# Turning z two ticks later in the sample bank, and adding the residual three ticks after its projection

## What was changed

`turn_z` stands ten ticks behind the gather in place of eight, so three ticks behind its `mix` in place of one, and it goes to the head of the tick, ahead of `turn_samples`. Its output goes from `y_bank` into the fourth block of columns of `s_bank`. With that, `turn_z` waits for ACT's copy of the samples turned before, `turn_samples` waits for ACT's copy of z, and `taps` waits for the `mix` of the tile before (`s_z`) and no more for ACT's copy of its z (`s_zev`). ACT's copy, the statistics and the store of z follow `turn_z`, since they use the same constant. The residual on DVE stands three ticks behind its projection in place of one. The depthwise steps are spread over ages 2 to 66 of the 75 in place of 2 to 68.

```diff
 N_TH = 3 * NT
-DVE_LAG = 1
+DVE_LAG, SUM_LAG = 1, 3
...
 LAG_DVE, LAG_PE = 1, 3
-LAG_TAPS, LAG_MIX, LAG_TURN = 6, 7, 8
+LAG_TAPS, LAG_MIX, LAG_TURN = 6, 7, 10
...
-    first, end = 2, TICKS - 6
+    first, end = 2, TICKS - 8
...
-assert PRODUCTS[-1][0] + DVE_LAG < TICKS and ATTEND[-1][0] + DVE_LAG < TICKS
+assert PRODUCTS[-1][0] + SUM_LAG < TICKS and ATTEND[-1][0] + DVE_LAG < TICKS
...
                 wait(pe, s_stev, sa.at(N_TH, n))
+
+                t = -(-(n + LAG_PE - LAG_TURN) // 3)
+                wait(pe, s_zev, sa.at(NT, t))
                 bank = s_bank
...
             def taps(sa, t):
                 wait(pe, s_stev, sa.at(N_TH, 3 * t + 3))
-                wait(pe, s_zev, sa.at(NT, t))
+                wait(pe, s_z, sa.at(NT, t))
...
-            def turn_z(sa, t):
+            def turn_z(sa, t, follow):
                 pe.wait_ge(s_z, sa.at(NT, t + 1))
-                pe.transpose(y_bank[0:C, P:2 * P], zt[:, sa.slot(NT, t, 2), :], ident[:, :]).then_inc(s_ztr, 1)
+
+                turned_before = 3 * t + LAG_TURN - LAG_PE
+                wait(pe, s_stev, sa.at(N_TH, turned_before if follow else min(turned_before, N_TH)))
+                wait(pe, s_zev, sa.at(NT, t))
+                pe.transpose(s_bank[0:C, 3 * P:4 * P], zt[:, sa.slot(NT, t, 2), :], ident[:, :]).then_inc(s_ztr, 1)
 
             def iteration(new, old, at, sa, last):
                 for tick in range(TICKS):
+                    im, n = sampling(tick, LAG_TURN, sa, last)
+                    if im is not None and n % 3 == 0:
+                        turn_z(im, n // 3, sa is not None)
                     im, n = sampling(tick, LAG_PE, sa, last)
                     if im is not None:
                         turn_samples(im, n)
                     im, n = sampling(tick, LAG_TAPS, sa, last)
                     if im is not None and n % 3 == 0:
                         taps(im, n // 3)
-                    im, n = sampling(tick, LAG_TURN, sa, last)
-                    if im is not None and n % 3 == 0:
-                        turn_z(im, n // 3)
...
-                act.activation(zc[:, k, a * P:(a + 1) * P], y_bank[0:C, P:2 * P], ACT.Copy).then_inc(s_zev, 1)
+                act.activation(zc[:, k, a * P:(a + 1) * P], s_bank[0:C, 3 * P:4 * P], ACT.Copy).then_inc(s_zev, 1)
...
-                            if st + DVE_LAG == age and name == "project":
+                            if st + SUM_LAG == age and name == "project":
                                 residual(ex, u, c)
```

## The program it belongs to

```python
# layer 0: expand, depthwise 3x3, project, add
h = relu(bn(einsum('oc,bchw->bohw', w1, x)))          # 96 -> 576 channels
h = relu(bn(dwconv3x3(h, wdw)))
x = x + bn(einsum('oc,bchw->bohw', w2, h))            # 576 -> 96: "project" and "residual"

# layer 1: spectral and spatial attention, then a deformable convolution
mag = abs(rfft2(x, norm='ortho'))                     # feeds ca and, with means of x, sa
y = x * ca * sa
magy = abs(rfft2(y, norm='ortho')).mean(1, keepdims=True)
aux = concatenate([y, coord, resize(magy)], 1)
offset, gate, y_base = conv3x3(aux, off), sigmoid(...), conv3x3(y, base)
sampled = grid_sample_taps(y, xx + off_x, yy + off_y) # 9 taps, bilinear
y_def = einsum('bcthw,oct->bohw', sampled, def_w) + def_b
z = (1 - gate) * y_base + gate * y_def
zn = batch_norm(z)                                    # mean and variance over all images
out = relu(zn + x)
```

## The kernel as it stood

| | before |
|---|---|
| median of 3 runs | 12418.48 us |
| lowest and highest | 12406.26 and 12425.34 us |
| the profiled execution | 12418.93 us |
| its span | 12416.8 us |
| PE, PEld busy | 10033.4 us (81%), 7927.5 us (64%) |
| DVE busy | 10395.7 us (84%) |
| ACT, POOL busy | 5401.4 us (44%), 8003.4 us (64%) |
| granted TensorE clock, mean | 0.808 of full speed |

### One profiled run, no edit

One profiled execution on the slowest core, in us unless ns is written; L12 is line 12 of the kernel. 1 busy time (PEld: TensorE's weight loads), 2 busy tenths in 40 slices (PEclk: granted clock), 3 DMA queues, 4 the chain that ended last, 5 costly groups with the idle time before them and its releaser, 6 DMA issues.

```text
span 12416.8 us, 203677 instructions
## 1 busy us (share of the span) xinstructions
PE 10033.4 (81%) x60102; PEld 7927.5 (64%) x60102; DVE 10395.7 (84%) x23311; ACT 5401.4 (44%) x10441; POOL 8003.4 (64%) x7204
## 2 busy tenths in 40 slices
PE   5888888888888888888888888888888888888740
PEld 2576666667666666766666676666677666667630
DVE  7788988988898898889889888988988898897642
ACT  3444444444444444444444444444444444444212
POOL 0166676766777676666767666666766677676750
PEclk7788878888887888888787988878888888888755
DMA  0255555555555555555555555555555555555569
GB/s 20 60 152 155 152 154 150 150 146 153 155 153 154 149 149 146 150 155 151 156 149 148 146 154 154 150 153 147 150 147 152 153 151 155 147 146 157 172 191 293
DMA packets 642169, 1869.67 MB, mean 151 GB/s; under 512 B 148071, under 2 KB 258159, under 8 KB 622582
## 3 DMA queue, kind: packets, MB, share of 16 engines
q0 software_dynamic: 460800, 1416.04, 40.4%
q1 hardware_dynamic: 180220, 439.85, 11.5%
HBM read 1573.36 MB, written 280.77 MB: 149 GB/s over the span
## 4 chain that ended last, share of the span: by engine, by line
PE 43%; DVE 29%; issue 13%; DMA 7%; ACT 5%; POOL 2%; SPq 1%; DVEq 0%; ACTq 0%; POOLq 0%
PE bank L806 17%; DVE gbuf L1296 13%; DVE sums L1164 8%; PE bank L826 7%; PE bank L664 6%; PE bank L818 3%; DMA xb<-x_scratch 2%; PE bank L694 2%; DMA abuf<-sa_scratch 2%; PE bank L653 2%; POOL gbuf L616 2%; PE bank L796 1%; PE bank L651 1%; PE bank L686 1%; PE bank L713 1%
## 5 line engine op out<-in xcount | busy, mean ns | idle before, releaser
L616 POOL DMA_INDIRECT gbuf<-corner_scratch,rowi x7200 | 8003.2, 1112 | 4000.1 <-issue 1979.4
L1296 DVE SCALAR_TENSOR_TENSOR gbuf<-gbuf,wts 128x192 f32<-128x192 f32 (+1 forms) x14400 | 4415.4, 361 | 294.6 <-DMA gbuf<-corner_scratch,rowi 245.0
L1164 DVE SCALAR_TENSOR_TENSOR sums<-hbuf,wdw,sums 128x784 f32<-128x784 f32 x3072 | 3171.7, 1032 | 24.6
L826 PE MATMUL bank<-wd,samp 97*128 97x96 f32 x14400 | 2206.1, 321 | 0.6 <-ACT zc L1057 0.6
L806 PE MATMUL bank<-wc,aux 102*128 102x164 f32 x14400 | 2190.1, 308 | 5.8 <-DMA aux<-freq_scratch 5.8
L806 PEld LDWEIGHTS bank<-wc,aux 102*128 102x128 f32 x14400 | 2089.7, 194 | 144.0 <-issue 77.2
L826 PEld LDWEIGHTS bank<-wd,samp 97*128 97x128 f32 x14400 | 2158.8, 238 | 15.9 <-issue 12.6
L1046 ACT ACTIVATE samp<-bank 96x384 f32<-96x384 f32 x2400 | 1162.8, 484 | 1792.5 <-PE bank L818 1780.1
L818 PE MATMUL bank<-ident,gbuf 128*96 128x128 f32 x7200 | 1476.8, 323 | 264.5 <-ACT samp L1046 134.3
L818 PEld LDWEIGHTS bank<-ident,gbuf 128*96 128x96 f32 x7200 | 964.4, 149 | 723.9 <-issue 485.5
L892 ACT ACTIVATE hbuf<-bank,scb 128x448 f32<-128x448 f32 (+1 forms) x1024 | 729.8, 713 | 992.4 <-PE bank L653 574.6
(11 more groups left out here) (149 smaller groups left out, 10701.2 us busy)
## 6 DMA issues: line engine op xcount, KB each, us to landing
corner_scratch<-cort SPq DMA_DIRECT2D x416, 384.0 KB
gbuf<-corner_scratch,rowi POOLq DMA_INDIRECT x7200
gbuf<-z_scratch SPq DMA_DIRECT2D x32, 1200.0 KB, 12.8
xb<-in_x SPq DMA_DIRECT2D x32, 1176.0 KB, 7.7
x_scratch<-xb SPq DMA_DIRECT2D x32, 1176.0 KB, 5.9
abuf<-sa_scratch SPq DMA_DIRECT2D x32, 1176.0 KB
xb<-x_scratch SPq DMA_DIRECT2D x32, 1176.0 KB, 16.4
out<-dwo SPq DMA_DIRECT2D x32, 1176.0 KB, 8.1
```

The lines of the kernel that those rows point to most:

```text
L616: pool.indirect_dma_start(out=gbuf[:, k, 4 * a:4 * a + 4, :].rearrange("p a c -> p (a c)"), out_offset=None, in_=corner_d[sa.par], in_offs ...
L826: mm = pe.matmul(y_bank[:, 0:C], samp[:, k, tap, :], wd[:, tap, :], start=(tap == 0), stop=(tap == TAPS - 1))
L1164: dve.scalar_tensor_tensor(out=ends if tap == TAPS1 - 1 else acc, in0=hb[:, dy:dy + QUART, dx:dx + W], scalar=wdw[:, k, tap + 1:tap + 2], ...
L1296: ins = dve.scalar_tensor_tensor(out=to, in0=step, scalar=wts[:, sa.par, t, THIRD * th + a, axis:axis + 1], in1=to, op0=ALU.mult, op1=ALU.add)
```

## Timing with the edit

The edit hardly moved the run time (+0.47%).

The changed kernel takes 12465.0 us (median of 7 runs, 12455.55 to 12488.31) where the kernel before takes 12410.92 us (median of 7 runs, 12403.3 to 12425.34). The ratio is 1.0047, with a 95% interval of 1.0035 to 1.0059: slower by about half a per cent. The profiled execution has a span of 12461.5 us and a mean granted TensorE clock of 0.811, against 12416.8 us and 0.808 before, so the loss is not that of a lower clock.

The account below looks back on a forecast made before the run. The prediction took PE and DVE to bound the kernel together, losing time waiting for each other. Its terms, 475.8 + 100 - 100 - 100, gave about 375 us less: 12,045 us, between 11,810 and 12,310 us.

Parts of the forecast that it names:

- about 476 us: Both later hand-overs: 475.8 us saved at the residual plus 100 us at mix, less 100 us of waits coming back.
- 475.8 us of waiting at the residual: DVE's wait at the residual for the projection held up on PE; it should go nearly whole as saved time.
- what comes back: PE waiting more often for lerp, and DVE for the matmuls ahead of mix: 100 us lost again.
- PE's stop of 863.3 us at z: PE stops at turn_z when DVE is late, 312 stops, and so holds the projection behind it in the tick.
- The mix's wait for taps: DVE's 286.3 us wait for taps, caused by late PE work; perhaps 100 us of it saved.
- The squeezed ticks: Depthwise work in 65 ticks, not 67: 4.4 us per image leave plain-convolution ticks; at most 142 us lost, 100 counted.
- the case that came about: Slower, chance 0.09: PE's own work limits, freed waits return elsewhere, squeezed ticks cost 142 us; about 12,560 us.
- The new wait for ACT's copy of z: On PE, it joins a wait that costs 134.3 us before the change; left out of the sum.

## Afterwards

### Why the prediction was wrong

**The main cause.** The change has a side edit, the spread of the depthwise steps over 65 ticks in place of 67, and that edit costs more than the two later hand-overs give. With the spread alone the kernel before took 12504.32 us against 12420.43 us (ratio 1.0070, 1.0048 to 1.0092). With the spread put back in the changed kernel it took 12373.99 us (ratio 0.9959, 0.9947 to 0.9970), where the changed kernel has 1.0047. The spread therefore costs 0.7 to 0.9%, some 84 to 109 us, and the later hand-overs together save 0.4%, some 46 us, where the prediction counted about 476 us for them.

**How the spread costs.** In ticks 40 to 61 of an image PE runs the plain convolutions: in one image it is busy for 97.18 of 98.00 us, while DVE has 80.83 us of work. The new spread ends two ticks earlier and takes 5 of 38 depthwise steps out of this stretch, 5 x 1.03 us = 5.2 us. The stretch does not get shorter for it. Over 23 images it took 99.1 us with the spread of before, 99.8 us with the narrower spread alone and 99.0 us with a spread two ticks narrower still, which leaves 29 steps there; DVE's idle time in it rose from 18.6 to 23.7 and 26.4 us. The rest of the image, where the steps went, took 263.5, 265.8 and 269.5 us. Narrowing as such does no harm: the same 65 ticks, starting two ticks later so that they end where they did before, kept 38 steps in the stretch, 19.1 us idle, and took 12309.04 us, 195 us less than the same width ending early (12504.32 us). That the moved steps are the reason fits all these numbers but is not shown alone, for both of the spreads that end earlier also move the projections on PE. And the number of steps in the stretch does not price every spread: one of 69 ticks has 42 of them and took 12626.09 us. There the second pair of projections moved two ticks later, DVE waited 781.9 us at the residual in place of 475.8 us, and ticks 40 to 61 took 104.8 us, with PE busy for 103.9 us.

**The step that failed: 475.8 us of waiting at the residual, counted nearly whole as time saved.** The wait itself fell as forecast, to 29.1 us. The time did not follow. With the residual alone moved the kernel took 12434.42 us against 12420.43 us (ratio 1.0010, 0.9997 to 1.0023). DVE waited 443 us less there and 480 us more at mix, at the corner differences, at the interpolation and at the sums of squares. Three of these four waits are for PE and ACT, whose work the lag does not shorten; the interpolation waits for gathers that have not landed. In 23 images of the steady part, 9.1 of the residual's 13.3 us per image stood in ticks 40 to 61, where PE sets the pace: there DVE stood idle for 18.6 us per image before and for 18.8 us with the residual late. The rest stood in ticks 25 and 26, and there too the idle time did not fall (ticks 21 to 28: 16.2 us before, 18.2 us with the residual late). A later place in the order only let DVE run to the next hand-over. The prediction took 100 us for what comes back; it was all of it.

**PE's stop of 863.3 us at z, as the cause of late projections.** The stop went, as forecast: in the changed kernel PE's idle time at z fell by 834 us. It came back elsewhere on PE: 518 us before the sample transposes (264.5 to 782.9 us), 273 us at two steps of the attention and 65 us before the taps, which now wait for a mix. With z alone moved the kernel was 0.76% faster (12328.22 us, 0.9924, 0.9901 to 0.9947), so the step is right in its sign, but the residual's wait fell by 67 us only, so most of that wait did not hang on PE's stop at z. Outside ticks 40 to 61 DVE has more work than PE (236.77 against 212.40 of 265 us in one image), and a lag of two ticks more does not change that.

**The mix's wait for taps, 100 of 286.3 us to be saved.** It rose to 356.6 us in the changed kernel, and to 471.2 us with the residual alone moved: DVE comes to mix earlier, and the taps do not.

**The squeezed ticks, 100 us of at most 142 us.** This term was right: 84 us alone, up to 109 us beside the rest. The prediction even named the case that came about, with a chance of 0.09: the freed waits return elsewhere and the squeezed ticks cost. Its 12,560 us for that case lies 95 us too high.

**The new wait for ACT's copy of z, left out.** It is 83.1 us on PE, in place of the 134.3 us for ACT's copy of the samples, and z alone in that bank gained 0.76%, so leaving it out did no harm.

**The rule behind it.** The Trainium skill, in "Perfetto Trace Analysis", section "Optimization Strategy", says that the most contended engine of a kernel can change over time, and that gaps are to be looked for on that engine within the stretch in question. The trace agrees: the residual's 475.8 us were gaps on DVE, and 9.1 of its 13.3 us per image stood in a stretch where PE was busy for 97.18 of 98.00 us.

**What stays open.** The two hand-overs late together (0.9959) gave less than z late alone (0.9924), though the residual late alone changed nothing measurable; why it costs beside the other is not shown. Nor is it shown why the two ticks' later start, with the narrow spread, made that kernel 0.8% faster than before; its gain stands outside ticks 40 to 61, which took 99.6 us. The steps moved out of that stretch and the projections moved with them were not tried apart, and neither were the later hand-overs together with the later start.

### What to carry to other kernels

Here a wait of DVE was not lost time where PE set the pace, so before a wait is counted as a gain, look at the busy time of the other engine in the same window. Where engines hand work to each other at many places, giving one place more slack can move the wait to the next one, as it did at the residual; price it by what the pacing engine saves in that stretch, not by the length of the wait. And an edit that only adapts a schedule to a new lag is a change of its own: try it alone, as here it decided the sign.

### What the runs showed of the hardware that was not expected

The granted TensorE clock differs by stretch of the image. In ticks 40 to 61 of one image, where PE works without a pause worth telling (97.18 of 98.00 us busy), it is 1.00, the 2.4 GHz level; over the other 265 us, where PE is busy for 212.40 us, the mean is 0.76, a mixture of 2.4 and 1.2 GHz. Over a whole run the mean is highest in the fastest kernel, 0.817 with the 65 ticks of depthwise work that start later and end as before (12290.2 us span), and lowest in the slowest, 0.796 with the 67 ticks that start two ticks earlier (12689.5 us span), with 0.808 before. PE's busy time for the same 60102 matmuls is 9911.0, 10150.9 and 10033.4 us in these three. Whether the lower clock made a kernel slower or longer pauses of PE made the clock lower was not separated. The clock does not follow the time everywhere: it is 0.811 both in the changed kernel (9983.4 us of PE) and with the narrower spread alone, and both are slower than before.
